# A fused attention and feed-forward layer on eight cores: quartered sums in the last block, and the first loads through two queues

### What is the reference?

```python
# L0_attn_Z_in: (4, 2048, 2048); everything float32
def attn(Z_in, A_l, r_l, B_l, C_l):            # D = 256, N = 2048
    X, Y = Z_in[:, :D, :], Z_in[:, D:, :]
    U = einsum('ij,bjn->bin', B_l, X);  W = einsum('ij,bjn->bin', C_l, X)
    att = relu(einsum('bdn,bdm->bnm', U, W))
    att = att.at[:, N - 1, N - 1].set(0.0)
    X_out = X + einsum('ij,bjm->bim', A_l, einsum('bdn,bnm->bdm', X, att))
    Y_out = Y + r_l * einsum('bdn,bnm->bdm', Y, att)
    return concatenate([X_out, Y_out], axis=1)

def ffn(x, gate_w, up_w, down_w, gate_s, up_s, down_s):   # 2048 -> 5632 -> 2048
    g = einsum('th,ih->ti', x, gate_w) * gate_s
    u = einsum('th,ih->ti', x, up_w) * up_s
    return einsum('ti,hi->th', silu(g) * u, down_w) * down_s

x = x + layernorm(attn(layernorm(x), ...))
x = x + layernorm(ffn(layernorm(x), ...))
```

### What does the change do?

The two tiles of the upper rows are loaded through two queues, SyncE's and ScalarE's, instead of all through SyncE's. The idle matmuls behind gT are 4 instead of 8. In the last block tiles 1 to 5 are also added and scaled in quarters, with the variance and the norm of the tile before placed between the quarters. Squares on ScalarE are taken in quarters for tile 7 alone; tile 6, which had quarters, now has them at full width, behind its joined sum. A quarter's addition releases its own PSUM bank.

```diff
     for k, (lo, hi) in enumerate(XCUT):
         for jt in range(2):
             xtop_ld[(jt, k)] = pg.dma(
-                "sync", f"xt{jt}{k}", xr[:, 2 + jt, lo:hi],
+                ("sync", "scalar")[jt], f"xt{jt}{k}", xr[:, 2 + jt, lo:hi],
                 t_xtop.ap()[jt * P:(jt + 1) * P, lo:hi])
...
-    idle(8, [])
+    idle(4, [])
...
         acc_t[(tt, k)] = pg.dv(lambda e: e.tensor_tensor(
             acc[:, tt, ks], acc[:, tt, ks], ps[:, bk, :], ALU.add),
             [part_t[k], acc_t[tt]])
+        tok_bank[bk] = (acc_t[(tt, k)],)
...
-    for tt in range(DT - 2):
-        if tt > 0:
-            banks = (0, 1, 2, 3) if tt % 2 == 0 else (4, 5, 6, 7)
-            t = down_mm(b, tt, banks, by_bank, never)
-            acc_add(b, tt, banks, t)
-        acc_t[(tt, None)] = acc_t[tt]
-        if tt >= 1:
-            variance(tt - 1)
-            rstd(tt - 1)
-        scaled(tt)
-        squares(tt)
-        means(tt)
-        if tt >= 1:
-            bias(tt - 1)
-            normed(tt - 1)
-            add_up(tt - 1)
...
     def part(tt, k):
         acc_part(tt, k, 4 * (tt % 2) + k)
         scaled(tt, k)
-        squares(tt, k)
...
-    tt = LAST - 1
-    down_mm(b, tt, (0, 1, 2, 3), by_bank,
-            lambda li, hc: li == BLKS[b] - 1)
+    def last_mm(tt):
+
+        banks = (0, 1, 2, 3) if tt % 2 == 0 else (4, 5, 6, 7)
+        down_mm(b, tt, banks, by_bank, lambda li, hc: li == BLKS[b] - 1)
...
+    acc_t[(0, None)] = acc_t[0]
+    scaled(0)
+    squares(0)
+    means(0)
+
+    for tt in range(1, LAST):
+        last_mm(tt)
+        part(tt, 0)
+        variance(tt - 1)
+        rstd(tt - 1)
+        part(tt, 1)
+        bias(tt - 1)
+        normed(tt - 1)
+        add_up(tt - 1)
+        part(tt, 2)
+        part(tt, 3)
+        joined(tt)
+        squares(tt)
+
+    tt = LAST
+    last_mm(tt)
     part(tt, 0)
-    part(tt, 1)
-    variance(tt - 1)
-    rstd(tt - 1)
-    part(tt, 2)
-    bias(tt - 1)
-    normed(tt - 1)
-    add_up(tt - 1)
-    part(tt, 3)
-    joined(tt)
-    tt = LAST
-    down_mm(b, tt, (4, 5, 6, 7), by_bank,
-            lambda li, hc: li == BLKS[b] - 1)
-    part(tt, 0)
-    joined_sq(tt - 1)
+    squares(tt, 0)
     variance(tt - 1)
     rstd(tt - 1)
     part(tt, 1)
+    squares(tt, 1)
     bias(tt - 1)
     normed(tt - 1)
     part(tt, 2)
+    squares(tt, 2)
     part(tt, 3)
+    squares(tt, 3)
     store(tt - 1, 0, R, nrm_t[(tt - 1, None)], "y0")
     joined(tt)
     joined_sq(tt)
```

### What did one profiled run look like?

The page is one execution under the profiler, slowest core; times in us unless marked ns, Lnnn a source line. Parts: engine busy times, 40 slices in busy tenths (PEclk is TensorE's granted clock), DMA queues, the critical chain, the costliest instruction groups (busy, mean ns, idle before and its releaser), DMA issues.

```text
span 1045.7 us, 12874 instructions; the slowest of 8 cores (1041.7 to 1045.7 us)
## 1 busy us (share of the span) xinstructions
PE 1007.7 (96%) x4797; PEld 465.4 (45%) x4893; DVE 590.6 (56%) x814; ACT 289.0 (28%) x427; POOL 52.6 (5%) x99
## 2 busy tenths in 40 slices
PE   6999999999999999999999999999999999999993
PEld 2445444444444444444444444444444444444441
DVE  4755666644654655555555555555554655554576
ACT  3645676622111111112112111111121111112266
POOL 0000000110001001001000010010010010001010
PEclk8999999999999999999999999999999999999997
DMA  8503331768326527428329229238248247339489
GB/s 234 113 1 121 121 122 81 139 110 134 61 41 105 97 41 118 84 41 133 69 41 154 48 46 156 41 61 141 41 71 131 43 82 118 57 65 166 116 126 196
DMA packets 18348, 101.09 MB, mean 97 GB/s; under 512 B 2160, under 2 KB 2288, under 8 KB 9456
## 3 DMA queue, kind: packets, MB, share of 16 engines
q0 software_dynamic: 13680, 75.77, 43.9%
q1 hardware_dynamic: 4608, 24.50, 6.9%
HBM read 152.95 MB, written 16.78 MB: 162 GB/s over the span
## 4 chain that ended last, share of the span: by engine, by line
PE 86%; DMA 4%; DVE 3%; ACT 3%; issue 2%; POOL 0%; DVEq 0%; ACTq 0%; POOLq 0%
PE ps L822 45%; PE ps L860 28%; PE ps L455 5%; DMA dwb<-dw 3%; PE ps L424 3%; PE ps L755 3%; DMA bcb<-bc 1%; DVE xr L520 1%; ACT lc L480 1%; PE ps L373 1%; DVE acc L849 1%; ACT lc L557 0%; ACT pc L345 0%; PE ps L404 0%; DMA xr<-xtop 0%
## 5 line engine op out<-in xcount | busy, mean ns | idle before, releaser
L822 PE MATMUL ps<-bop,wr 128*128 128x512 bf16 x2299 | 516.4, 379 | 2.8
L822 PEld LDWEIGHTS ps<-bop,wr 128*128 128x128 bf16 x2352 | 230.0, 98 | 277.4 <-issue 0.3
L860 PE MATMUL ps<-dwb,hdn 128*128 128x512 bf16 x1322 | 305.4, 379 | 2.2 <-DMA dwb<-dw 0.9
L875 DVE TENSOR_TENSOR acc<-acc,ps 128x2048 f32<-128x2048 f32 x70 | 160.2, 2288 | 213.6 <-PE ps L860 213.6
L860 PEld LDWEIGHTS ps<-dwb,hdn 128*128 128x128 bf16 x1344 | 131.2, 98 | 160.6 <-issue 3.2
L795 ACT COPY tmp<-ps 128x512 f32<-128x512 f32 x126 | 73.3, 582 | 347.9 <-PE ps L822 347.9
L803 DVE TENSOR_TENSOR tmp<-tmp,ps 128x512 f32<-128x512 f32 x126 | 86.5, 686 | 93.0 <-ACT tmp L795 46.5
L455 PE MATMUL ps<-att,xT 128*128 128x512 bf16 x497 | 116.4, 379 | 1.2 <-DVE xT L352 0.3
L782 DVE TENSOR_TENSOR wr<-wr 128x1024 bf16<-128x1024 bf16 x168 | 114.2, 686 | 4.7 <-DMA wr<-gu 0.2
L733 ACT ACTIVATE sg<-tmp,cpks 128x512 bf16<-128x512 f32 x63 | 45.5, 722 | 237.1 <-DVE tmp L803 237.1
L455 PEld LDWEIGHTS ps<-att,xT 128*128 128x128 bf16 x512 | 49.2, 98 | 57.3 <-issue 1.3
(11 more groups left out here) (96 smaller groups left out, 405.7 us busy)
## 6 DMA issues: line engine op xcount, KB each, us to landing
wr<-gu POOLq DMA_DIRECT2D x44, 1024.0 KB, 10.2
dwb<-dw POOLq DMA_DIRECT2D x42, 512.0 KB, 17.7
xr<-x SPq DMA_DIRECT2D x8, 1024.0 KB, 6.5
y<-xr SPq DMA_DIRECT2D x8, 1024.0 KB, 3.9
y<-acc POOLq DMA_DIRECT2D x6, 1024.0 KB, 9.0
xr<-xtop SPq DMA_DIRECT2D x4, 512.0 KB, 9.0
x1r<-y SPq DMA_DIRECT2D x2, 1024.0 KB, 7.0
dsB<-dsr SPq DMA_DIRECT2D x1, 1024.0 KB, 12.9
```

The lines of the kernel that those rows point to most:

```text
L822: t = pg.pe(lambda e, c=c: e.matmul(ps[:, bk, :], wr[:, m % WS, ws, c * P:(c + 1) * P], bop[:, bs, c, :], start=(k in (1, 2, 5) and c == 0 ...
L860: t = pg.pe(lambda e, gi=gi, li=li, hc=hc: e.matmul(ps[:, banks[hc], :], hdn[:, gi % HS, tt * P:(tt + 1) * P], dw_at(gi)[:, hc * MQ:(hc + ...
L875: acc_t[tt] = pg.dv(lambda e: e.tensor_tensor(dst, dst, src, ALU.add), [t, acc_t[tt]])
```

### How fast was the old version?

| what | value |
|---|---|
| time, median of 3 runs | 1046.93 us (1046.7 to 1047.22) |
| the profiled execution's own time | 1047.22 us |
| its span on the slowest core (core 6) | 1045.7 us; the others from 1041.7 |
| TensorE busy | 1007.7 us, 96% |
| VectorE busy | 590.6 us, 56% |
| ScalarE busy | 289.0 us, 28% |
| chain that ended last, by engine | PE 86%, DMA 4%, DVE 3%, ACT 3%, issue 2% |

### What happened to the run time?

The kernel needs nearly the same time, 0.16% more.

The kernel took 1048.74 us (median of 20 runs) against 1047.1 us for the kernel before on the same chips: ratio 1.0016, 95% interval 1.0009 to 1.0022. It is slower by 1.6 us; 1045.4 us had been forecast. Runs in which one die was granted a lower clock (three of these 20, up to 1249.74 us) count in the medians and not in the ratios.

A forecast was written before the change was run, and what follows sets the result against it. The prediction took TensorE, busy for 96% of the span, as the bound, with time to regain only at start and end. 1.3 us (start) + 0.3 (tail) = 1.6 us less gave 1045.4 us, range 1042.8 to 1047.4.

The forecast's parts named there:

- The second queue helps the row sums, but they were not last: Start, upper rows: the second load queue helps their sums but gains nothing, since ScalarE casts gT first, which waits for bc.
- bc's landing at no change, 1.5 us either way: Start: bc's load, issued when the first load lands, was put at no change in landing time, 1.5 us either way.
- Four idle matmuls fewer save 1.7 us of TensorE's queue; 1.3 count: Start, before the first V product: 1.7 us less queue, of which 1.3 us count because Xn is ready about then.
- its way to a slower time: Start: queues starve bc by 3 us and TensorE's clock rises later, giving 1049.2 us; chance of slower 0.07.
- The tail gains about 0.3: Last block: tile 6's last quarter 0.7 us sooner, less 0.35 given back by tile 7, about 0.3 us gained.
- the 0.7 us: Last block: VectorE adds tile 6's last quarter near 1025.6 us instead of 1026.31, 0.7 us sooner.
- The cycle: Last block: from one tile's last quarter to the next's about 6.95 us, against 6.91 for TensorE's tile.
- The 0.35 us given back: Last block: tile 7 loses 0.35 us since tile 6's squares now run whole after its last quarter.
- the whole of the start: Start, up to the first V product: forecast 1.3 us sooner, all from the four fewer idle matmuls.

### Why was the prediction wrong?

**The main cause of the outcome is the second load queue at the start.** The whole change took 0.16% (1.6 us) longer, where 1.6 us less had been forecast. With the upper rows' loads put back into one queue and all else kept, the ratio to the kernel before was 1.0003 (0.9994 to 1.0012); with the two queues alone put into the kernel before it was 1.0017 (1.0007 to 1.0026). The fewer idle matmuls come second: alone they gave 1.0009 (1.0000 to 1.0019).

The loss is made before the second V product, the matmuls that make the second part of V some 26 us into the kernel. In all ten profiled executions, whatever their start, the mean span of the eight cores is 1017.7 to 1018.1 us longer than the mean start of that product with the old last block, and 1017.2 to 1017.3 us with the new one. That start was 26.45 to 27.15 us in the four profiled kernels that load the upper rows through two queues (a fifth, which also let the x tiles in early, is left out), and 24.81 to 26.86 us in the five that use one; the means of these, 26.74 and 25.56 us, differ by 1.2 us, as do the mean spans over all compared runs (1.23 us more with the two queues alone). The two ranges overlap, and two executions with the same start, one queue and four idle matmuls, had 25.03 and 26.86 us: one execution of each kernel couldn't have shown this.

**"The second queue helps the row sums, but they were not last": it didn't help.** After the last statistics of the upper rows VectorE joined them at 14.38 us in the mean over the cores, before at 14.12. On the slowest core of the whole change they had become the last: its chain runs through the statistics, joined from 14.29 us on, and gT's matmuls began at 13.30. The DMA engines were nearly full with one queue (on core 0 before, a share of 0.99 and 0.95 in the microseconds from 3 to 5, and of 0.85 to 1.07 in the windows of 2 us from 5 to 25 us). Two pieces sent at the same time land together and late: the first piece, 512 KB of the upper rows that release bc's load and the 17 warm-up matmuls, at 8.66 us instead of 5.52 in the mean. The Trainium skill, "DMA: Bandwidth & Descriptors", section "Issuing engines are not separate DMA queues", says that DMAs started by different engines run on the same 16 DMA engines and interleave, and that only the issuing time is saved; the trace agrees, with 8.66 against 5.52 us for the first piece.

**"bc's landing at no change, 1.5 us either way": in the mean this held, and the queues cost time all the same.** bc was issued with the first piece, some 3 us later, and then loaded faster (4.0 to 4.9 us on the eight cores instead of 6.7 to 9.6), so gT's mean moved by 0.4 us only, 14.06 to 14.48. The later release by itself was tried with one queue, by letting bc's load and the warm-up matmuls wait for the second piece: it cost 0.08% (-0.01 to 0.18%) and left gT at 14.06 us. Two queues with the first piece early again (5.66 us, ScalarE's loads waiting for it) and the x tiles held back were still 0.16% slower; there the other pieces came later instead, the statistics were joined at 14.92 us, and V waited 0.68 to 1.54 us for Xn on six cores. So the late release is not needed for the loss, and whether it makes up none, half or all of it in the change isn't settled.

In the traces of the two-queue kernels with eight idle matmuls the cores are far apart: first V product at 18.4 to 20.6 us on one core of each pair of neighbours, at 15.4 to 17.1 us on the others (16.17 to 19.48 in the kernel before, 16.66 to 18.59 in the whole change). The time is that of the slowest core. The Trainium skill, "HBM Reference", section "Specifications (TRN2)", says that the two cores of a domain share its bandwidth; the pattern by pairs fits that, but no run here shows which shared path it is. Nor is the pattern the whole cost: over all compared runs with the queues alone the shorter span of a pair grew by 0.95 us and the longer by 1.50. How exactly two queues make the start later is left open.

**"Four idle matmuls fewer save 1.7 us of TensorE's queue; 1.3 count": this was read from one core, and the term, forecast as a gain of 1.3 us, is zero or a loss.** On the slowest core before, the eight idle matmuls ran at half clock (3.41 us) and V came right behind them. On five of the eight cores they took 1.89 us, and V waited another 0.60 us for Xn: there was nothing to save. With four idle matmuls instead of eight and nothing else changed the kernel took 1047.33 us against 1046.52, a ratio of 1.0009 (1.0000 to 1.0019). In the whole change the first V product came at 17.62 us in the mean, 0.2 us later than before.

**Missing from the sum: the clock of the first scores.** The first 24 score matmuls, which multiply V with Xn right behind the first V product, began at a granted clock of 0.5 (1.2 GHz) on seven of eight cores: 6.84 us in the mean, 5.99 before, and 7.8 us instead of 5.2 on the slowest core of each. That alone took back the 2.5 us by which the slowest core's first V product was sooner. The prediction had the clock only in its way to a slower time, together with a bc that comes 3 us late; bc came 0.4 us late in the mean, and the slow scores came without it. Both edits of the start go with them: in the profiled executions (again without the one that let the x tiles in early) the scores took the short 5.2 us on 18 of 24 cores with one queue and eight idle matmuls, on 8 of 16 with two queues and eight, on 7 of 16 with one queue and four, and on 1 of 16 with two and four. How much is due to which isn't settled: two executions with one queue and four idle matmuls had means of 5.71 and 6.84 us.

**"The tail gains about 0.3": the size is about right by luck, the way was wrong.** The forecast was that in the last block VectorE would add tile 6's last quarter 0.7 us sooner and tile 7 give back 0.35. On the slowest cores the addition of tile 6's last quarter came 45.78 us after tile 0's addition, against 45.79 before: none of the 0.7 us came. The cycle was 7.0 us per tile, as forecast (6.95), but in the first cycle VectorE waited 0.64 us for ScalarE, which loads a table for 1.28 us ahead of its first logarithm; in the old order VectorE was at its full-width scaling (2.29 us) meanwhile and didn't wait. The 0.35 us given back are there: VectorE ended 0.37 us later in the mean. What wasn't in the sum are the stores. The tiles' accumulating DMAs are spread more evenly, the last ones issued 3.7 and 1.2 us sooner in the block, and the last stores land in 2.5 instead of 4.0 us on the slowest cores; from VectorE's end to the end of the span it is 3.34 instead of 4.61 us in the mean. That the spreading is what made the stores faster fits the rows; no run tried it alone. The new last block alone gave a ratio of 0.9996 (0.9987 to 1.0005), with a mean span 0.86 us shorter.

The parts add up: 1.0021 (1.0012 to 1.0031) for the two edits of the start and 0.9996 for the last block give 1.0017; measured were 1.0016. So the step that failed is the whole of the start, forecast at 1.3 us sooner: the kernel with the two edits of the start alone took 2.0 us longer (1048.5 against 1046.52).

### What carries over to other kernels?

Before a load is moved to a second queue, look at the DMA share: where the engines were already full, here, the second queue brought no bytes sooner; it let a later piece share with the one that everything waits for. Read the start from all eight cores, not from the slowest one: what held V on that core (idle matmuls at half clock) didn't exist on five others. And read it from more than one execution: two with the same start differed by 1.8 us at the second V product, more than the effect. In a last block, count the transfers still in flight as well as the engine that ends last: here a vector chain grew by 0.37 us, and the block still ended 0.9 us sooner.

### What was not expected of the hardware?

- With the same program on all cores, two queues and eight idle matmuls, one core of each pair of neighbours had its 512 KB pieces after 10.1 to 11.3 us and the other after 6.9 to 8.1 us, in the one execution that was profiled.
- A 256 KB cast load issued 3 us later landed at the same time: 4.5 to 5.6 us instead of 6.7 to 9.6.
- With two queues, letting the first 1 MB x tile in at 6.7 to 8.8 us instead of 11.2 to 14.9 took the kernel from 0.16% to 0.43% above the kernel before.
- The same 24 matmuls took 5.2 us on some cores of one execution and 6.8 to 8.1 us on others.
